# First stage of a conditioned transformer block: another order of loads and of TensorE's turns

**Profiler page.** How to read it: one execution, slowest core, us unless ns; L and a number is a source line. 1 busy time by engine, 2 the same in 40 slices (tenths; PEclk the granted TensorE clock), 3 DMA queues, 4 the chain that set the end, 5 groups by cost and what they waited for, 6 DMA issues and landing times.

```text
span 2188.5 us, 30720 instructions
## 1 busy us (share of the span) xinstructions
PE 2140.5 (98%) x11326; PEld 1441.3 (66%) x11326; DVE 1288.8 (59%) x2872; ACT 928.9 (42%) x1780; POOL 951.9 (43%) x380
## 2 busy tenths in 40 slices
PE   6999999999999999999999999999999999999999
PEld 5888885454445455444554544678888888888887
DVE  4777876777777777777777756695312222122122
ACT  2111114566566565666566566435322222222222
POOL 2001006979889697997979884660000000000000
PEclk9999999999999999999999999999999999999999
DMA  6538348136252343625135223595201011011010
GB/s 231 211 135 293 135 154 192 37 85 130 65 127 49 91 101 69 141 54 126 41 92 123 65 74 98 188 329 185 76 31 58 1 58 58 1 58 47 12 39 20
DMA packets 129309, 223.28 MB, mean 102 GB/s; under 512 B 8574, under 2 KB 26054, under 8 KB 128968
## 3 DMA queue, kind: packets, MB, share of 16 engines
q1 hardware_dynamic: 108568, 180.43, 30.3%
q10 hardware_dynamic: 20592, 40.90, 5.0%
HBM read 146.31 MB, written 74.98 MB: 101 GB/s over the span
## 4 chain that ended last, share of the span: by engine, by line
PE 86%; DVE 8%; issue 2%; POOL 2%; DMA 1%; ACT 1%; SPq 0%; DVEq 0%; POOLq 0%; ACTq 0%; PEldq 0%
PE p_acc L1975 16%; PE m_hid L1961 16%; PE st L1445 12%; PE acc L860 12%; PE o_ps L1462 11%; PE mx L1425 11%; PE r_ps L1469 3%; DVE part L1305 2%; POOL psum_k L1202 2%; DVE unused L1301 2%; PE r_ps L1483 1%; PE acc L836 1%; PE misc L814 1%; PE tp L824 1%; PE mx L1498 1%
## 5 line engine op out<-in xcount | busy, mean ns | idle before, releaser
L1244 ACT ACTIVATE prob<-st 128x512 f32<-128x512 f32 (+3 forms) x1280 | 608.1, 543 | 389.8 <-PE st L1445 371.8
L1202 POOL TENSOR_TENSOR psum_k<-psum_k,prob 128x2048 f32<-128x2048 f32 (+1 forms) x150 | 662.6, 4417 | 20.1 <-ACT prob L1244 4.9
L1305 DVE TENSOR_REDUCE part<-mx 128x1 f32<-128x512 f32 x707 | 455.0, 683 | 88.1 <-PE mx L1425 86.6
L1445 PE MATMUL st<-q_st,k_st 98*128 98x512 f32 (+3 forms) x1280 | 484.6, 391 | 3.2 <-PE r_ps L1469 1.4
L1425 PE MATMUL mx<-k_st,qx_st 96*128 96x512 f32 (+3 forms) x1196 | 467.4, 407 | 13.8 <-DVE part L1305 3.8
L1862 DVE TENSOR_TENSOR m_g_lo<-m_g,m_g_hi 128x512 fp32r<-128x512 f32 x128 | 88.6, 692 | 479.6 <-ACT m_g_hi L1779 479.4
L1445 PEld LDWEIGHTS st<-q_st,k_st 98*128 98x128 f32 x1280 | 242.0, 189 | 186.5 <-issue 104.0
L1425 PEld LDWEIGHTS mx<-k_st,qx_st 96*128 96x128 f32 x1196 | 224.3, 189 | 168.2 <-DVE part L1305 101.2
L1301 DVE CUSTOM_DVE_ANT_0 unused<-mx,mask_row 128x512 bf16<-128x512 f32 (+2 forms) x489 | 228.0, 486 | 128.8 <-PE mx L1425 125.0
L1772 ACT ACTIVATE m_g<-m_hid,vcol 128x512 f32<-128x512 f32 x128 | 88.2, 689 | 471.3 <-PE m_hid L1961 471.3
L1462 PE MATMUL o_ps<-prob,v_sb 128*32 128x512 f32 (+3 forms) x2560 | 281.6, 545 | 0.7 <-POOL prob L1185 0.7
(11 more groups left out here) (186 smaller groups left out, 2576.3 us busy)
## 6 DMA issues: line engine op xcount, KB each, us to landing
k_st<-qk_scratch SPq DMA_DIRECT2D x96, 256.0 KB, 8.1
qx_st<-qk_scratch SPq DMA_DIRECT2D x96, 256.0 KB, 4.9
q_st<-qk_scratch SPq DMA_DIRECT2D x96, 256.0 KB
qk_scratch<-st_hi ACTq DMA_DIRECT2D x16, 1024.0 KB, 4.2
qk_scratch<-st_lo ACTq DMA_DIRECT2D x16, 1024.0 KB, 6.8
xs<-in_x_dram SPq DMA_DIRECT2D x8, 1024.0 KB, 8.8
v_sb<-v_scratch SPq DMA_DIRECT2D x8, 1024.0 KB, 16.3
o_scratch<-o_sb SPq DMA_DIRECT2D x32, 256.0 KB, 2.3
```

The source lines that it names most:

```text
L1202: nc.gpsimd.tensor_tensor(dst, src, prob[:, s % BUF, :, m:], ALU.add).then_inc(pool_added, 1)
L1244: nc.scalar.activation(prob[:, s % BUF, h, m:], st[n % RING][:, m:], ACT.Exp, scale=SCALE).then_inc(exp_done, 1)
L1305: nc.vector.tensor_reduce(most, bank[:, 0:w], AX.X, ALU.max).then_inc(mx_free, 1)
L1445: nc.tensor.matmul(st[n % RING][:, m:], k_st[u][0:MROWS, h, kt * P:(kt + 1) * P], q_st[0:MROWS, pos % 2, h, m:], start=True, stop=True).th ...
```

**Timings so far.**

| what | value |
| --- | --- |
| time, median of 3 (lowest to highest) | 2183.54 us (2181.78 to 2183.62) |
| the profiled execution | 2190.59 us, span 2188.5 us, mean granted clock 0.995 |
| TensorE matmul busy | 2140.5 us (98%) |
| VectorE, ScalarE, GpSimd busy | 59%, 42%, 43% |
| DMA throughput, 10 to 20 us | 384 GB/s |
| statistics of chunk 0 on VectorE start | 15.80 us |
| last normalized row of chunk 0 | 22.08 us |
| first `first_tiles` matmul | 31.21 us |

**Reference program.**

```python
mod = silu(cond) @ Wada + bada                      # (2, 6*512)
sh_a, sc_a, gt_a, sh_m, sc_m, gt_m = split(mod, 6, axis=1)
xn = layernorm(x, g1, be1)                          # x: (2, 2048, 512), f32
xm = xn * (1 + sc_a) + sh_a
x = x + gt_a * attention(xm, Wqkv, Wproj, bproj)    # causal, 16 heads of 32
xn = layernorm(x, g2, be2)
xm = xn * (1 + sc_m) + sh_m
x = x + gt_m * (gelu(xm @ W1 + b1) @ W2 + b2)       # hidden 2048
```

**Change tried.** SyncE loads the rows of chunk 0 and the small vectors ahead of the first part of Wqkv, which now comes after the second load of Wada. TensorE turns the vectors between the fourth and the fifth column of the modulation and not ahead of the first. VectorE copies the turned vectors and splits the weights of q after the norm of chunk 0; ScalarE splits the weights of q after the square root. In `first_tiles` TensorE turns tile t + 2 ahead of the matmuls of tile t and not behind them, and VectorE's modulation of tile t waits until the low part of tile t - 2 is done.

```diff
             load_ada(0)
-            load_w(0)
             load_x(0, 0)
             for at, v in vecs:
                 n = v.shape[0] // P
                 sp.dma_start(vrow[at:at + n, :], v.rearrange("(t p) -> t p", p=P)).then_inc(v_loaded, 16)
             load_ada(1)
-            load_w(1)
-            load_w(2)
+            for w in range(3):
+                load_w(w)
             load_x(1, 1)
...
             nc.scalar.activation(silu[:, 0, :], acc[3][:, 0:KT * BATCH], ACT.Exp, scale=-1.0).then_inc(silu_e, 1)
-            w_high(0)
             act.wait_ge(var_ready, 1)
             nc.scalar.activation(sd[:, :], ve[:, :], ACT.Sqrt).then_inc(sd_ready, 1)
-            for w in (1, 2):
+            for w in range(3):
                 w_high(w)
...
-            dve.wait_ge(small_pe, 2)
-            nc.vector.tensor_copy(K.vcol[:, :], acc[2][:, 0:V_ROWS]).then_inc(small_dve, 1)
...
             def first_y(t):
                 dve.wait_ge(tp_ready, t + 1 + 1)
+                if t >= 2:
+                    dve.wait_ge(xm_ready, 2 * (t - 1))
...
-            w_low(0)
             statistics(0, 0)
             norm(0, 0)
+            dve.wait_ge(small_pe, 2)
+            nc.vector.tensor_copy(K.vcol[:, :], acc[2][:, 0:V_ROWS]).then_inc(small_dve, 1)
+            w_low(0)
             dve.wait_ge(small_dve, 2)
             dve.wait_ge(small_pe, 3)
             columns(0)
...
             ins.then_inc(small_pe, 1)
-            pe.wait_ge(v_loaded, 16 * len(vecs))
-            nc.tensor.transpose(acc[2][:, 0:V_ROWS], vrow[:, :], K.ident[0:V_ROWS, 0:V_ROWS]).then_inc(small_pe, 1)
             pe.wait_ge(small_dve, 1)
             for m in range(8):
+                if m == KT:
+                    pe.wait_ge(v_loaded, 16 * len(vecs))
+                    nc.tensor.transpose(acc[2][:, 0:V_ROWS], vrow[:, :], K.ident[0:V_ROWS, 0:V_ROWS]).then_inc(small_pe, 1)
                 if m % KT == 0:
                     pe.wait_ge(ada_loaded[m // KT], 16)
...
                 for t in range(KT):
+                    if t + 2 < KT:
+                        turn(0, t + 2)
                     pe.wait_ge(xm_ready, 2 * (t + 1))
                     for j in range(KT):
...
                         if t == KT - 1:
                             ins.then_inc(acc_ready, 1)
-                    if t + 2 < KT:
-                        turn(0, t + 2)
```

**Forecast.** The prediction took TensorE, busy 98% of the span, as the bound over most of the kernel. An earlier projection, minus 6.4 us, and earlier tile turns, minus 4.1, summed to minus 10.5 us: 2172.5 us, range 2168 to 2177.5.

**Effect.** About level: a run takes 0.35% less time than it did.

| | before | after |
| --- | --- | --- |
| median (lowest to highest), 14 executions each | 2183.58 us (2181.37 to 2188.85) | 2177.89 us (2172.57 to 2181.44) |
| profiled execution | 2190.59 us, span 2188.5 us | 2176.47 us, span 2174.7 us |
| mean granted clock of that execution | 0.995 | 0.996 |

The ratio is 0.9965, 95% interval 0.9956 to 0.9974: 7.6 us less (0.0035 x 2183.5), 5.7 us by the medians of the 14 executions each. The interval leaves out 1, so the gain is clear of the noise. The two spans alone are 13.8 us apart: 11.8 of that stands ahead of the second half of chunk 0 (51.96 against 40.16 us), the other 2.0 behind it. The fourth and sixth experiments show that this pair of executions makes the gain look too large.

The account below looks back on a forecast made before the run.

Parts of the forecast that it names:

- The first tile's matmul: Start of the projection: near 24.8 us instead of 31.21, as the modulation's first half awaits only its weights; minus 6.4 us.
- Turning the tiles earlier: In `first_tiles`: two waits of TensorE, 4.52 us together, go; a turn's 0.45 us stays in the stream; minus 4.1 us.
- the sum: First stage: minus 6.4 us for the projection's start and minus 4.1 for the early turns, together minus 10.5 us.
- Pace: The 48 matmuls, first 12 at 0.43 us, last 24 at 0.24: reaching the fast pace sooner would gain 1 to 3 us more.
- strongest way to no gain: All 48 matmuls stay at 0.43 us and the last weights land 3 us later: 3 us gain left, 2180 us.
- What the first stage saves should reach the end: Whole kernel: TensorE is busy 98% of the span, so the first stage's saving should arrive at the end.
- The time: Whole kernel: 2172.5 us, range 2168 to 2177.5; chance of faster by over 0.2% 0.90, within 0.2% 0.08, slower 0.02.

Follow-up runs that it names:

- fourth: The changed kernel run once more, nothing altered, beside the kernel before: median 2176.85 us, ratio 0.9961 to the kernel before.
- sixth experiments: The kernel before run once more, nothing altered, for a second trace: 2183.09 us, one execution.
- run 14: Not a label of a run: the words say that TensorE had run 14 us of narrow matmuls, two columns each, ahead of the first tile's matmuls.

**Why the prediction was right in its mechanism and too low in its time.**

The main cause of the measured gain: before the change all 64 modulation matmuls stood behind the load of the small vectors, which nothing in them reads. TensorE started them at 13.43 us; after the change it starts them at 6.46 us, and the first tile's matmul starts at 24.57 us instead of 31.21. With the vectors turned ahead of the modulation again, and nothing else put back, it starts at 28.59 us and the ratio to the kernel before goes from 0.9965 to 0.9981. With the old order of loads put back alone, and the vectors still turned between the two halves of the modulation, it starts at 25.83 us. The smaller cause is the early turning of the tiles: with tile t + 2 turned behind the matmuls of tile t again, the ratio is 0.9977.

Point by point:

- The first tile's matmul, which begins the projection, was to start 6.4 us earlier, since the first half of the modulation waits for its own weights alone: right. The traces have 6.64 (31.21 to 24.57), and 6.4 between a second pair (31.38 to 25.00). The forecast moments, 6.5, 13.4, 20.7 and 24.8 us, were measured at 6.46, 13.42, 20.63 and 24.57. The prediction named no share for the order of the loads: with the old order put back alone the start is 25.83 us, so the order is worth 1.3 us there. The ratio is 0.9965 in both; that they are equal is luck of the clock, for the executions with the old order had a mean granted clock of 0.9971 and those of the change 0.9961, and at an equal clock the old order is about 1 us slower.
- Turning the tiles earlier, minus 4.1 us: right in the mechanism, a little large. In executions without a stretch at half clock the 48 matmuls of chunk 0's first part, with their turns and pauses, took 18.45 us before (31.38 to 49.83) and 14.09 after (24.57 to 38.66), 4.4 less, but the next item gives back part. With the turns put behind again the time rose by 2 to 3 us.
- A term was missing from the sum: the wait for a free accumulator behind these matmuls, ahead of the second half of chunk 0, grew from 0.72 and 0.68 us in the two traces before to 1.51 us, 0.8 lost. TensorE now arrives earlier than ScalarE's first copy, which stands behind the square root for chunk 1 and so behind VectorE's statistics (ending at 38.55 us).
- Pace: it was left open whether a continuous stream reaches the fast pace sooner and gains 1 to 3 us more. The first twelve matmuls took 5.30 us against 5.18 and 5.46 before, so there is no gain there. The second twelve took 4.62 us in the trace that the prediction was worked out from and took 3.01 in another of the same kernel; the first had a granted clock of 0.57 from 39 to 43 us and the second 1.00. Against the first trace those matmuls run faster after the change, against the second there is next to nothing to gain. The "strongest way to no gain" also had a wrong count: with 12 and about 9 of the 48 matmuls at the slow pace before, all 48 at that pace are some 27 more and not 21, which would have left about 2 us and not 3.
- "What the first stage saves should reach the end": right at an equal clock, to within about 1 us. The first stage saves 6.6 + 4.4 - 0.8 = 10.2 us in the traces (50.50 to 40.16 is 10.3), and at equal mean clocks the executions are 9.2 to 10.5 us apart. The changed kernel, delayed by 10.0 to 10.4 us by three awaited loads at its start, took 11.5 us more in the mean, about 11.1 at an equal clock, so later stages absorb nothing. The step is less exact for the early turns: with tile t + 2 turned behind tile t's matmuls again the second half of chunk 0 started 5.1 us later, an estimated 3.4 without a stretch at half clock, and the time at an equal clock was about 2.3 us longer.
- The time: 2172.5 us was forecast and 2177.89 measured, 0.4 above the range's upper end of 2177.5; the ratio on the 2183.54 us of the first runs gives 2175.9, inside. The step that failed is the carry of the sum, minus 10.5 us, to the median, which took the clock as the same in both. Over all executions with a recorded clock the changed kernel had a mean granted clock of 0.9961 and the kernel before 0.9970, and each 0.001 costs 1.7 to 2.1 us. At an equal clock the gain is about 9.4 us, and the lower clock brings it down to the 7.7 us between the means. The 0.8 us of the longer wait for an accumulator is the other part that the traces show.

Left open: whether that lower clock is the change's doing. The four variants of the changed kernel had means of 0.9959 to 0.9971, so it may be the chance of 21 executions; all 65 executions of the changed kernel and its variants have a mean of 0.9964, beside 0.9970 for 45 of the kernel before, which leans towards the change but does not settle it. Open, too, are 1 to 2 us: the delayed kernel starts the second half of chunk 0 when the kernel before does (50.55 and 50.50 us) and stands 1.1 us above it at a mean clock of 0.997 (2186.34 and 2185.28 us). The profiled execution of the kernel with the vectors turned first had a mean granted clock of 1.000, and others of the same kernel went down to 0.994. What starts such a stretch was not tried. In the first stage it stood only behind the pause ahead of the second tile, in two of the three traces that have this pause and in none of the five that don't, so part of what the early turns gain may be such stretches avoided.

The new order on VectorE and ScalarE wasn't put back by itself either. The trace after the change allows an estimate: VectorE's split of the first weights ends at 19.14 us there, and from the start of the statistics to the last normalized row it takes 6.3 us. With the split ahead of the statistics, as before, the last row would be ready near 25.4 us instead of 15.45, well after the modulation's end at 20.63. By that estimate the turn's new place, with the new order of loads, would have brought little without the new order on VectorE.

The Trainium skill, page "TensorE: Matmul & The Clock Gate", section "Part 1: The HAM clock gate (the "warmup" mystery)", says that the monitor behind the clock looks at the engine in windows that run free of the kernel, so that one kernel shows different numbers of slow matmuls from run to run. By that rule two executions of the kernel before may differ behind the pause ahead of the second tile, and the two traces agree: 4.62 and 3.01 us for the same twelve matmuls.

**What to carry to other kernels.**

Ask of every operation at the head of a TensorE queue whether the work behind it reads what it waits for: here one transpose of 0.35 us, waiting for a few small loads, held back 13.8 us of matmuls, and moving it was worth more than reordering the loads it waited for (the first tile's matmul starts at 25.83 us with only the order of loads old, at 28.59 with only the turn's place old, and at 31.21 in the kernel before). Look also at what the other engines do ahead of their part of the same chain. With a ring of two buffers whose slot is already free, produce tile t + 2 before consuming tile t, not behind. When a saving is a few thousandths of the time, compare executions at the same mean granted clock, or the spread of the clock (10 us between executions here) hides it or swells it: one pair of traces said 13.8 us and the medians of 14 executions 5.7, where the kernels are about 9.4 apart at an equal clock.

**What the runs showed of the hardware.**

- Mean granted clock and time go together within one kernel: the kernel before ran 2180.40 us at 1.000 and 2191.10 at 0.995; the changed one 2172.58 at 0.999 and 2182.33 at 0.995.
- The pace of the matmuls and the recorded clock do not always agree. After the change the first matmuls start 0.43 us apart, and 0.23 apart from 30 us on, while the windows over both show a granted clock of 1.00:

```profile
24.00:28.00 4.00, 3.44 (x8) 2.76 (x9) 2.09 (x3) 0.63 (x1) 4.00 (x3) 1.00 0.21 74
28.00:32.00 4.00, 4.00 (x18) 3.18 (x18) 1.66 (x2) 0.63 (x1) 4.00 (x4) 1.00 0.00 0
```

512 columns in 0.43 us is 1.2 GHz and in 0.23 us near 2.4 GHz. This slow start is in all eight traces: at least the first eight of the twelve matmuls start about 0.43 us apart, and the twelve take 4.76 to 5.46 us. Ahead of them TensorE had run 14 us of narrow matmuls (two columns each), then turned tiles with pauses, the last of 0.80 us after the change.
